# A gated recurrence behind an attention layer: W_emb first in the load queue, first scores ahead of the sixth projection, two pieces of work reordered in the steady loop and at the change of stage

**Profile.** One profiled execution on the slowest core, in us unless ns is written; L12 is line 12 of the kernel. 1 busy time (PEld: TensorE's weight loads), 2 busy tenths in 40 slices (PEclk: granted clock), 3 DMA queues, 4 the chain that ended last, 5 costly groups with the idle time before them and its releaser, 6 DMA issues.

```text
span 1887.7 us, 59111 instructions
## 1 busy us (share of the span) xinstructions
PE 1790.7 (95%) x23849; PEld 1234.5 (65%) x23849; DVE 1231.7 (65%) x5026; ACT 894.7 (47%) x3176; POOL 397.9 (21%) x473
## 2 busy tenths in 40 slices
PE   5699999999999999799999999999999999999986
PEld 4577777777777776566666666666666666666653
DVE  3677776777777777456666666666666666666665
ACT  3566777667677776223333333333333333333332
POOL 3233333333333333101111111111111111111111
PEclk8899999999999999899999999999999999999999
DMA  5021011111111103354343443533435334352330
GB/s 190 18 101 35 35 35 35 43 38 35 35 43 38 35 24 72 91 91 83 64 84 60 80 75 64 85 63 79 72 64 91 59 76 74 65 89 58 70 57 13
DMA packets 130489, 118.79 MB, mean 63 GB/s; under 512 B 9932, under 2 KB 108440, under 8 KB 130216
## 3 DMA queue, kind: packets, MB, share of 16 engines
q1 hardware_dynamic: 130216, 115.00, 28.4%
HBM read 73.01 MB, written 41.94 MB: 61 GB/s over the span
## 4 chain that ended last, share of the span: by engine, by line
PE 90%; DVE 3%; ACT 2%; issue 2%; DMA 2%; POOL 1%; SPq 1%; POOLq 0%; DVEq 0%
PE ps L611 38%; PE ps L583 16%; PE ps L405 14%; PE ps L442 6%; PE ps L476 4%; PE ps L431 4%; PE ps L459 3%; PE ps L413 1%; POOL xl L1072 1%; DMA xres<-in_x_dram 1%; PE ps L466 1%; DVE xf L637 1%; PE ps L486 1%; ACT xh L908 1%; ACT qT L930 1%
## 5 line engine op out<-in xcount | busy, mean ns | idle before, releaser
L611 PE MATMUL ps<-whh,hT 128*32 128x192 f32 x16384 | 749.7, 329 | 19.8 <-DVE hT L865 16.8
L611 PEld LDWEIGHTS ps<-whh,hT 128*32 128x32 f32 x16384 | 484.3, 109 | 285.0 <-issue 90.7
L1031 ACT ACTIVATE v<-ps 128x128 f32<-128x128 f32 x512 | 139.4, 272 | 393.2 <-PE ps L611 393.2
L1135 POOL TENSOR_TENSOR outG<-hG,GI 128x128 f32<-128x128 f32 x256 | 116.4, 455 | 986.4 <-DVE hG L858 986.4
L837 DVE SCALAR_TENSOR_TENSOR v<-v,ps 128x64 f32<-128x64 f32 x512 | 111.7, 218 | 268.7 <-ACT v L1031 268.7
L1035 ACT ACTIVATE v<-v 128x64 f32<-128x64 f32 x512 | 131.2, 256 | 306.4 <-DVE v L845 306.4
L946 ACT ACTIVATE P<-ps,nmx 128x256 f32<-128x256 f32 x512 | 242.6, 488 | 24.8 <-DVE nmx L666 24.8
L1081 POOL TENSOR_TENSOR rq<-msq,mh 128x16 f32<-128x16 f32 x64 | 187.1, 2923 | 5.3
L666 DVE TENSOR_REDUCE nmx<-ps 128x2 f32<-128x512 f32 x256 | 164.8, 686 | 28.9 <-PE ps L431 28.0
L854 DVE TENSOR_TENSOR v<-v,v 128x64 f32<-128x64 f32 x512 | 115.4, 225 | 95.3 <-ACT v L1035 95.3
L405 PE MATMUL ps<-wqh,xh 128*128 128x512 f32 x384 | 164.5, 428 | 8.1 <-POOL xl L1072 8.1
(11 more groups left out here) (101 smaller groups left out, 2414.3 us busy)
## 6 DMA issues: line engine op xcount, KB each, us to landing
gscr<-nat SPq DMA_DIRECT2D x96, 256.0 KB, 2.8
GI<-gscr SPq DMA_DIRECT2D x128, 192.0 KB, 6.4
xb<-in_x_dram SPq DMA_DIRECT2D x16, 512.0 KB, 3.7
xres<-in_x_dram SPq DMA_DIRECT2D x32, 256.0 KB, 2.7
xscr<-x1s SPq DMA_DIRECT2D x32, 256.0 KB, 2.0
x1n<-xscr SPq DMA_DIRECT2D x32, 256.0 KB, 2.6
GI<-xscr SPq DMA_DIRECT2D x128, 64.0 KB, 3.0
out_dram<-outG SPq DMA_DIRECT2D x128, 64.0 KB, 2.7
```

The source lines that it names most:

```text
L611: last = pe.matmul(ps[32 * j:32 * j + 32, q, 0:192], hT[:, 32 * c:32 * c + 32], whg[:, c, :, 128 * j + 64 * q:128 * j + 64 * q + 64], star ...
L1031: s.activation(v_rz[:, q, :], ps[:, q, 64:192], ACT.Tanh, scale=0.5).then_inc(s_tr, 1)
L1135: g_.tensor_tensor(outG[:, tt % 2, k, :], hG[:, t % 2, :], GI[tt % 2][:, k, 4, :], ALU.add).then_inc(s_og, 1)
```

**Old kernel.**

| what | value |
|---|---|
| measured time, median of 3 | 1892.01 us |
| profiled execution, its own time | 1889.59 us |
| its span | 1887.7 us |
| PE (TensorE matmul) busy | 1790.7 us, 95% |
| DVE (VectorE) busy | 1231.7 us, 65% |
| ACT (ScalarE) busy | 894.7 us, 47% |
| POOL (GpSimd) busy | 397.9 us, 21% |
| share of the chain that ended last, by engine | PE 90%, DVE 3%, ACT 2%, issue 2%, DMA 2% |
| granted TensorE clock, mean | 0.988 |

**Reference program.**

```python
# x (16, 256, 512), cond (16, 512)
scale, shift = split(cond @ W_emb + b_emb)                 # (16, 512) each
xn = rms_norm(x, g_norm) * (1 + scale) + shift
q, k, v = split_heads(xn @ W_qkv)                          # 16 heads of 32
q, k = rms_norm(q, g_q), rms_norm(k, g_k)
o = softmax(q @ k.T * 32 ** -0.5) @ v
x = x + o + o @ W_out
# then a GRU over the 256 rows, 16 sequences at a time, started from cond
gi = x_t @ W_ih + b_ih;  gh = h @ W_hh + b_hh
r, z = sigmoid(gi_r + gh_r), sigmoid(gi_z + gh_z)
n = tanh(gi_n + r * gh_n);  h = (1 - z) * n + z * h
out_t = x_t + h
```

**Change tried.** Seven edits go together. The queue loads the condition and W_emb ahead of x, and x of batch 1 ahead of W_out. Batch 0's products start on the parts of W_qkv and x that are there, with a second buffer `xf1` in the memory of PT. The first scores come after five projections; the sixth (q of rows 128 to 255) and its transpose go into the loop. `bhh` moves to the memory of `oh`, so the first exponentials no longer wait for the bias sum. The preparation of W_out goes from VectorE to GpSimd. `x_high` of a batch's first half goes from the end of ScalarE's unit 6 to its start. The loads of the recurrence are issued behind the residual of batch 15, and VectorE's first transpose of h moves behind the loop.

```diff
@@ -27,7 +27,7 @@
 
 
 
-PASS = [("rows", 1, 0), ("rows", 1, 1)]
+PASS = [("rows", 1, 0), ("rows", 1, 1), ("project", 0, 1, 0)]
...
-    if _b and _u == 0:
+    if _u == (0 if _b else 1):
         PASS += [("turn", _b, 1, 0)]
...
+        a_oh = base[0]
...
+        xf1 = PT[:, 2:4, :, :].rearrange("p j k t -> p j (k t)")
...
-        base[0] = a_P
+        base[0] = a_oh
...
+            sp.dma_start(cnat, cond).then_inc(s_lcd, 16)
+            sp.dma_start(wemb, W_emb.rearrange("(c p) n -> p c n", p=128)).then_inc(s_lwe, 16)
             load_x(0)
-            sp.dma_start(cnat, cond).then_inc(s_lc, 16)
...
+            load_x(1)
             sp.dma_start(wout, W_out.rearrange("(c p) n -> p c n", p=128)).then_inc(s_lwo, 16)
...
-            load_x(1)
...
+                if b:
+                    store_x1(b - 1, 0)
+                    load_residual(b - 1, 1)
+                    store_x1(b - 1, 1)
+                load_residual(b, 0)
                 if b == NB - 1:
...
-                if b:
-                    store_x1(b - 1, 0)
-                    load_residual(b - 1, 1)
-                    store_x1(b - 1, 1)
-                load_residual(b, 0)
...
-                pe.wait_ge(s_xlo, 2 * b + 2)
-                if b == 0:
-                    pe.wait_ge(s_wsd, (2, 1, 3)[g])
+                if b:
+                    pe.wait_ge(s_xlo, 2 * b + 2)
                 for c in range(KC):
+                    if b == 0 and c < 3:
+
+                        pe.wait_ge(s_xlo, 1 if c < 2 else 2)
+                        pe.wait_ge(s_wsd, (3, 1 if c == 0 else 2, 4)[g])
                     if c == KC - 1 and between:
-                        passed(between)
+                        between()
...
-                    pe.wait_ge(s_qk0[0], 2)
-                    pe.wait_ge(s_v, 2)
+                    pe.wait_ge(s_qk0[0], 1)
+                    pe.wait_ge(s_v, 1)
...
+                elif U == 0:
+                    pe.wait_ge(s_v, 2)
...
-            pe.wait_ge(s_lc, 176)
+            pe.wait_ge(s_lcd, 16)
...
@@ -510,23 +517,25 @@
             project(0, 0, 1, 2)
             project(0, 1, 1, 3)
             project(0, 0, 0, 4)
-            project(0, 1, 0, 5)
             turn(0, 0, 1, 0)
+
+            project(0, 0, 2, 2)
             turn(0, 1, 1, 1)
-            for i in range(2):
-                pe.wait_ge(s_nrm, i + 1)
-                project(0, i, 2, 2 + i)
-                pe.wait_ge(s_qk0[1], i + 1)
-                turn(0, i, 0, i)
             for half in range(2):
                 bank_free(("rows", 1, half))
                 x_transpose(1, half, BANK["rows", 1, half])
+
+            def turn_first_q():
+                pe.wait_ge(s_qk0[1], 1)
+                turn(0, 0, 0, 0)
+
+            project(0, 1, 2, 5, turn_first_q)
...
             scores(0)
+            passed(("project", 0, 1, 0))
...
-                        passed(("project", n, 1, 1))
+                        passed(("project", n, 1, 1), None if b else ("turn", 0, 1, 0))
...
+                xo = xf1 if b < 2 and half else xf
...
+            def wq_low(k, g, c0, c1):
+                n = slice(g * D, (g + 1) * D)
+                v.wait_ge(s_ws, k + 1)
+                v.tensor_tensor(wql[:, c0:c1, n], wstage[:, c0:c1, n], wqh[:, c0:c1, n].bitcast(F32),
+                                ALU.subtract).then_inc(s_wsd, 1)
...
-                    affine(0, 0, 0)
-                    affine(0, 1, 1)
+            affine(0, 0, 0)
+            affine(0, 1, 1)
+            wq_low(0, 1, 1, KC)
+            wq_low(1, 0, 0, KC)
             squares(0, 0, 1)
+            wq_low(2, 2, 0, KC)
             squares(0, 1, 1)
-            for i in range(2):
-                normalize(0, i, 1)
-                squares(0, i, 0)
-                keep_turned(i, 1, i)
-            for i in range(2):
-                normalize(0, i, 0)
-                keep_turned(i, 0, i)
+            normalize(0, 0, 1)
+            keep_turned_k(0)
+            squares(0, 0, 0)
+            normalize(0, 1, 1)
             x_scale(1)
+            keep_turned_k(1)
             affine(1, 0, BANK["rows", 1, 0])
+            normalize(0, 0, 0)
             affine(1, 1, BANK["rows", 1, 1])
-            v.wait_ge(s_lwo, 16)
-            for c in range(KC):
-                v.tensor_tensor(wout[:, c, 128 * c:128 * c + 128], wout[:, c, 128 * c:128 * c + 128], ident, ALU.add).then_inc(s_wi, 1)
-            v.wait_ge(s_woh, 1)
-            v.tensor_tensor(wo_l, wout, wo_h.bitcast(F32), ALU.subtract).then_inc(s_wi, 1)
-            v.wait_ge(s_bl, 32)
...
+                if U == 0:
+
+                    v.wait_ge(s_xlo, 4)
                 v.tensor_copy(PT[:, 2:4, :, :], pP[:, 2:4, :, :]).then_inc(s_pd, 1)
                 if U:
                     high(U - 1)
                     low(U - 1)
+                if U == 0:
+                    squares(0, 1, 0)
+                elif U == 1:
+                    normalize(0, 1, 0)
...
+            v.wait_ge(s_b0, 64)
+            v.transpose(hT, hG[:, 1, :]).then_inc(s_hc, 1)
             x1_low(0, F[2])
...
-                if U == 0 and h == 0:
-                    s.wait_ge(s_bias, 1)
...
+            wq_high(1)
+            x_high(0, 0)
+            x_high(0, 1)
+            wq_high(0)
+            wq_high(2)
             square(1)
-            for k in range(4):
-                s.wait_ge(s_qkv, k + 1)
-                if k >= 2:
-                    s.wait_ge(s_red, k - 1)
-                s.activation(sq[:, k % 2, :], ps[:, 2 + k, :], ACT.Square).then_inc(s_sq, 1)
-            keep_v(0, 0)
-            keep_v(0, 1)
-            x_high(1, 0)
-            x_high(1, 1)
+            square_first(0)
+            square_first(1)
             s.wait_ge(s_wi, KC)
             s.copy(wo_h, wout).then_inc(s_woh, 1)
-
+            square_first(2)
+            keep_v(0, 0)
+            x_high(1, 0)
+            s.wait_ge(s_qT, 3)
+            s.activation(qT[0][:, 0, :, :], ps[:, 0, :].rearrange("p (c t) -> p c t", c=KC), ACT.Copy,
+                         scale=gqs).then_inc(s_qk0[0], 1)
+            keep_v(0, 1)
+            x_high(1, 1)
             exps(0, 0)
             exps(0, 1)
+            keep_raw(0, 1, 0)
+            square_raw(0, 1, 0)
             for U in range(NU):
                 b, u = U // 8, U % 8
                 n, m = b + 1, b + 2
+                if u == 6 and m < NB:
+                    x_high(m, 0)
                 s.wait_ge(s_P, 2 * U + 1)
                 if U:
                     s.wait_ge(s_pv, U)
@@ -1001,7 +1030,7 @@
                 keep_recips(U)
                 if U + 1 < NU:
                     exps(U + 1, 1)
-                if u == 0 and b:
+                if u == (0 if b else 1):
                     keep_turned(b, 1, 0)
                 if n < NB:
                     if u in (0, 1):
...
-                    if u in (6, 7) and m < NB:
-                        x_high(m, u - 6)
+                    if u == 7 and m < NB:
+                        x_high(m, 1)
...
             rsqrt_x(0)
             x_low(0, 0)
             x_low(0, 1)
+            g_.wait_ge(s_lwo, 16)
+            for c in range(KC):
+                w = wout[:, c, 128 * c:128 * c + 128]
+                g_.tensor_tensor(w, w, ident, ALU.add).then_inc(s_wi, 1)
             rsqrt_x(1)
             rsqrt(0, 0, 1)
             rsqrt(0, 1, 1)
             rsqrt(0, 0, 0)
-            rsqrt(0, 1, 0)
             x_low(1, 0)
             x_low(1, 1)
+            rsqrt(0, 1, 0)
+            g_.wait_ge(s_woh, 1)
+            for c in range(KC):
+                g_.tensor_tensor(wo_l[:, c, :], wout[:, c, :], wo_h[:, c, :].bitcast(F32), ALU.subtract).then_inc(s_wi, 1)
```

More of the change, by code:

```diff
@@ L40 @@
         PASS += [("out", _b, 0)]
-    if _b and _u == 0:
+    if _u == (0 if _b else 1):
         PASS += [("turn", _b, 1, 0)]
-    elif _b and _u == 2:
+    if _b and _u == 2:
         PASS += [("out", _b - 1, 1)]
@@ L195, in sem @@
             return ctx.enter_context(nc.semaphore(name))
-        s_x, s_xr, s_lc, s_lwe, s_lwo, s_bl = (sem(n) for n in ("x", "xres", "consts", "wemb", "wout", "biases"))
+        s_x, s_xr, s_lcd, s_lc, s_lwe, s_lwo, s_bl = (
+            sem(n) for n in ("x", "xres", "cond", "consts", "wemb", "wout", "biases"))
         s_lw = {g: sem(f"wqkv{g}") for g in range(3)}
-        s_id, s_cT, s_cTs, s_cp, s_cd, s_ca, s_ss, s_aff, s_ws, s_wsd, s_woh, s_wi, s_bias = (
-            sem(n) for n in ("ident", "cond_turned", "cond_kept", "cond_proj", "cond_low", "cond_high", "ss", "aff", "wq_high",
+        s_id, s_cT, s_cTs, s_vn, s_vT, s_cp, s_cd, s_ca, s_ss, s_aff, s_ws, s_wsd, s_woh, s_wi, s_bias = (
+            sem(n) for n in ("ident", "cond_turned", "cond_kept", "consts_turned", "consts_kept", "cond_proj", "cond_low", "cond_high", "ss", "aff", "wq_high",
                              "wq_low", "wo_high", "wo_low", "bias_sum"))
@@ L296, in _ @@
```

(106 more changed lines are left out.)

6 lines of the change are left out of this document (removed).

**After the run.** Faster: a run takes 1.8% less time than it did.

The changed kernel takes 1856.72 us (median of 4 runs, 1854.67 to 1860.83), against 1891.44 us for the kernel before on the same chips. The ratio is 0.9821 with a 95% interval of 0.9802 to 0.984: faster by about 35 us, inside the forecast range of 1846 to 1862 us, 4 us above the forecast of 1853 us.

What follows compares the result with a forecast made beforehand. The prediction took TensorE to set the time in the loop and a chain of loads and small steps the setup. Loop 18, setup 19 and change of stage 2 us make 39 off 1892: 1853 us, range 1846 to 1862.

Steps and rivals of the forecast that it cites:

- The setup: Before the loop: first exponentials move from 62.1 us to near 41 us, 21 us won, 19 us after GpSimd's delays.
- GpSimd's delays in units 1 and 2: Batch 0: GpSimd, which also has W_out's parts, holds back these units for about 2 us.
- The head of the chain: Setup loads: W_emb first wins about 3.5 us; starting on half of x and one W_qkv chunk about 4 more.
- The step that failed: Setup: scores need three projections of q and k, two of v, and GpSimd's powers; exponentials near 41 us, 21 us won.
- The change of stage: Loop to recurrence: later W_hh frees the residual, but most is given back at the x1 tile; 2 us won.
- the stall of the last but one residual: Change of stage: it waits 13.5 us behind W_hh, costing TensorE about 4 us and some us at low clock.
- The loop's term: Batch loop: moving `x_high` ahead of ScalarE's copy of PT removes all 14 TensorE waits for `rTs`, 18 us.

**Why the prediction came out right, and where two of its terms did not.**

**The main cause.** The largest part of the gain is one rounding on ScalarE, moved from the end of a unit to its start. With that edit alone the kernel before took 1869.85 us in place of 1889.0, ratio 0.9898 (0.9877 to 0.9919). In each of 14 batches VectorE's second affine map waited up to 3.2 us for GpSimd's low part, and that for the rounding; VectorE works in order, so the scaling `rTs` behind it came late, and TensorE waited 18.1 us in 14 places. The forecast said 18 us; the traces show 20.4 to 20.9. The term was too small because a split run of transposes costs more than its wait: the eight take 1.02 us in one piece, and 0.60 and 0.66 us in two.

**The setup: right mechanism, too large.** The forecast was 21 us up to the first exponentials, less 2 us for GpSimd's delays in units 1 and 2. The first exponentials came 16.1 us earlier (45.98 against 62.11 us), the first copy of PT (the exponentials turned) on ScalarE, which marks the first unit, 17.0 us, and 13.5 us of it were left at unit 7 of batch 0. The head of the chain came out near the forecast: the first projections began 6.8 us earlier (20.62 against 27.38 us), where 7.5 were foretold. W_emb's place is worth 3.2 to 3.6 us of it (with W_emb alone put back behind x the first copy came at 52.63 us, against 49.43 and 48.99 in two profiles of this setup). Taking W_out's preparation and the bias sum out of the way of the exponentials is worth 6.2 us at the first copy and 4.3 us in the time (3 to 7 by the interval), as that edit alone on the kernel before showed. What is left, 7 to 8 us by subtraction, was not run alone; it holds the start on half of x and the shorter chain of projections, and 0.9 us of it comes with TensorE's clock: before the change TensorE stood idle for 11.9 us until the first exponentials were there, the granted clock was 0.50 from 60 to 65 us, and from the first exponentials to the first copy it took 4.31 us, against 3.45 us at a clock of 1.00 in the changed kernel.

The step that failed put the exponentials near 41 us; they started at 45.98. The forecast counted GpSimd's powers for k and q, but not that they would start late:
- GpSimd waited 2.6 us for W_out. The load of batch 1's x, now ahead of W_out in SyncE's order, waits for the transposes of batch 0's x and is issued at 18.42 us, W_out at 18.83 (9.05 before). With the two swapped the wait was gone and the first copy came at 46.72 us. The swap's own share of these 2.3 to 2.7 us is not shown: in that execution the 16 small matmuls ahead of the transposes and the transposes took 1.96 and 1.07 us in place of 3.60 and 1.95, though no edit touches them. They were as quick in the execution without the additions (below), and there W_out was issued at 15.75 us with the order of the loads unchanged.
- The additions to W_out take 3.77 us on GpSimd, where VectorE took 0.89, and the powers stand behind them. Three of the four took 0.46 us each; the fourth took 2.51 us beside VectorE's split of the last third of W_qkv. With the additions left out altogether the first copy came at 46.82 us, no earlier than with the swap: a step of GpSimd that takes 0.20 us alone then took 2.17 us beside the same split. The powers began at 29.66 us without the additions and at 29.55 with them and the swap, so it is that split which holds them there, and the additions are not shown to cost anything of their own.
- In both of these runs the first exponentials started at 43.3 to 43.4 us. About half of the missing 5 us is so accounted for; of the other half no run isolates the cause, and the 2 us for which GpSimd's small step waited for the split would cover most of it.

VectorE and GpSimd slowed each other in the first units too. In unit 1 `ol` (the low part of the attention's output) took 1.27 us for 0.29 and `raw` (the scaling of a block of q) 1.75 for 0.68 beside GpSimd's four subtractions for W_out's low part. Together that is 2.05 us, and TensorE waited 2.0 us there; with the subtractions moved and the additions left out, that unit took 5.70 in place of 7.74 us. The Trainium skill ("SBUF — State Buffer", section "Who interferes with whom") says that a VectorE instruction with two SBUF inputs contends with a GpSimd instruction that reads SBUF, and that the pair of ports they share is an exclusive lock. The trace agrees for additions and subtractions: `ol` and `raw` have two SBUF inputs each, and each went back to its usual length without the subtractions, while the copy of PT, which reads PSUM alone, kept its 0.68 us beside them. GpSimd's second low part of batch 0 took 2.80 us beside VectorE's split of W_qkv (1.26 for the first), and two parts of that split 6.08 us. It does not agree for the powers: the bias sum, also with two SBUF inputs, ran inside a power of GpSimd (52.47 us in 51.72 to 54.62) and took 1.22 us, as in the kernel before with GpSimd idle.

The 2 us taken off for the first units were 3.5 in the profile after. Of these 1.6 us are a low clock: the stretch from 65 to 70 us had a granted clock of 0.66 (a mean of the levels of 1.2 and 2.4 GHz), and unit 4 began 6.75 us after unit 3. With the recurrence's loads put back and the setup unchanged, the same stretch had 1.00, unit 4 began 5.55 us after unit 3, and the first units lost 1.9 us in all.

**The change of stage: as forecast, and next to nothing.** The forecast was that the stall of the last but one residual goes and that most of it comes back at the first x1 tile, 2 us net. In the profile after, the stall's 5.7 us are won (the changed kernel's lead over the one before grows from 33.9 to 39.6 us) and 4.1 us given back: the store of x1 queues behind W_hh and takes 10.87 us, and TensorE waits 6.0 us. With the loads of W_hh alone put back both effects turned around, and from unit 3 of batch 15 to the first seed the means are 51.5 us over four profiles with these loads in front and 51.2 us over four with them behind. So this part of the change moves nothing that the runs can tell from zero. The Trainium skill ("DMA: Bandwidth & Descriptors", section "Queues, rings and completion order") states that each engine takes the descriptors of a ring in order; the trace agrees, since the store took 2.0 us (737.99 to 740.01) where W_hh was loaded earlier, and 10.87 us behind it.

**The sum.** The forecast was 18 + 19 + 2 = 39 us, 1853 us; the marks say 20.4 + 13.5 + 1.6 = 35.5 us, and the medians 34.7 us. The loop's term was 2 us too small and the setup's 5.5 us too large, and the errors partly cancel: that the total came within 4 us is in part luck.

**What to carry to other kernels.**

- A short wait that stands once per batch can be worth more than a long setup (here 20.4 us against 13.5): follow TensorE's wait back through the in-order engines to the small operation that stands last in its unit, and look whether its engine sits idle earlier.
- A load behind one that waits for a buffer waits too: here W_out was issued at 18.83 us in place of 9.05, and GpSimd waited 2.6 us for it. In an in-order queue, put what waits on compute behind what does not.
- Work moved to an idle engine costs what it takes there, what stands behind it, and what it slows on its neighbour: read all three before calling it free. And compare the parts that no edit touches before giving a difference of 2 us between two profiles to an edit.

**What the runs showed of the hardware.**

- VectorE and GpSimd slow each other in both directions: VectorE's 0.29 us operation took 1.27 beside GpSimd's subtractions, and GpSimd's 0.20 us operation 2.17 beside VectorE's split of W_qkv. With the subtractions moved the first took 0.29 us again; behind the end of the split, as in the changed kernel, the second took 0.20. GpSimd's powers did not do this: VectorE's bias sum took 1.22 us beside one, as without.
- The granted clock differs between runs after the same work. From 60 to 65 us TensorE was busy 3.43 us in the changed kernel and 3.42 with the loads put back; from 65 to 70 us the clock was 0.66 in the first and 1.00 in the second, and 1.6 us of time went with it. A single profile of a setup carries at least that much chance: 16 small matmuls and eight transposes near 13 us took 3.60 and 1.95 us in some executions and 1.96 and 1.07 us in others, with no edit on them.
- The recurrence, the same program in all kernels, took 1077.8 to 1085.0 us from its first seed to the end. A gain of a few us has to be read from marks within a stage.
